# Hand-overs between the stages of a two-sequence transformer block: what stands at the beginning, at the end of each sequence's expert passes and ahead of attention

## What was changed

It touches six places. (1) TensorE runs four matmuls of a tile of ones into bank 7 at the start, before it waits for the constants. (2) The first sequence's x is loaded in two halves, and the first weight pair is loaded between them; the bias column b1 is loaded from ScalarE's queue instead of ahead of x; an up pass waits for its w1 parts alone, a down pass for the w2 parts. (3) y_out starts the first two of the four banks of y one unit earlier. (4) The second sequence's first two up passes, their gelu and their split stand ahead of the first one's qkv, which uses banks 2 to 5 now. (5) The squares, sums and norms stand in units 4 to 7 of their quads, not in every second unit. (6) In the first scores of attention two matmuls of the identity stand where later the product with v does.

```diff
@@ -256,6 +256,9 @@
         def setup_bank(m):
             return bank((4, 5, 6, 7, 3, 0, 1, 2, 2, 3, 0, 1)[m])
 
+        def qkv_bank(i):
+            return 2 + 2 * (i % 2)
+
         def x2_bank(w):
             return bank((2, 3, 6, 7)[w % 4])
 
@@ -272,6 +275,7 @@
         out_rows = out.rearrange("b l c -> (b l) c")
 
 
+        x_first = sem("x_first")
         x_in = [sem(f"x_in{b}") for b in range(NB)]
         const_in = sem("const_in")
         wproj_in = sem("wproj_in")
@@ -279,6 +283,7 @@
         bias_in = sem("bias_in")
         late_in = sem("late_in")
         consts_made = sem("consts_made")
+        ones_made = sem("ones_made")
         pool_step = sem("pool_step")
         setup_filled = sem("setup_filled")
         hi_out = sem("hi_out")
@@ -295,6 +300,7 @@
         act_passed = sem("act_passed")
         pool_passed = sem("pool_passed")
         raw_in = [sem(f"raw_in{i}") for i in range(2)]
+        w1_ready = sem("w1_ready")
         w_split = sem("w_split")
         w_part = sem("w_part")
         hid_made = sem("hid_made")
@@ -466,9 +472,9 @@
 
         @block.sync
         def _(sp):
-            def load_x(b):
-                sp.dma_start(x_tm[:, b * LT:(b + 1) * LT, :],
-                             a["x"][b].rearrange("(i p) c -> p i c", p=P)).then_inc(x_in[b], 16)
+            def load_x(i0, i1, done):
+                sp.dma_start(x_tm[:, i0:i1, :], a["x"].rearrange("b (i p) c -> p (b i) c", p=P)[:, i0:i1, :])\
+                    .then_inc(done, 16)
 
 
             chosen = {}
@@ -495,12 +501,11 @@
                 sp.dma_start(parts_d[b, k].rearrange("s p n -> p s n"), parts[u % 2][:].bitcast(F32))\
                     .then_inc(parts_out[u % 2], 16)
 
-            sp.dma_start(b1_col[:, 0:FC], col(a["sb1"]),
-                         allow_slow_non_contiguous=True).then_inc(b1_in, 16)
-            load_x(0)
-            for k in range(2):
-                load_pair(0, 0, k)
-            load_x(1)
+            load_x(0, LT // 2, x_first)
+            load_pair(0, 0, 0)
+            load_x(LT // 2, LT, x_in[0])
+            load_pair(0, 0, 1)
+            load_x(LT, TT, x_in[1])
             sp.dma_start(qkv_raw[:], a["w_qkv"].rearrange("(r p) c -> p r c", p=P)).then_inc(wproj_in, 16)
             sp.dma_start(proj_raw[:], a["w_proj"].rearrange("(r p) c -> p r c", p=P)).then_inc(wproj_in, 16)
             for k in range(2):
@@ -612,8 +617,8 @@
                 ins.then_inc(pool_step, 1)
                 pool.wait_ge(pool_step, steps[0])
 
+            pool.memset(ones[:], 1.0).then_inc(ones_made, 1)
             pool.memset(ident[:], 0.0)
-            pool.memset(ones[:], 1.0)
             pool.memset(tri[:], 1.0)
             pool.memset(wowr[:], 0.0).then_inc(wowr_base, 1)
             link(pool.memset(pick_row[:], 0.0))
@@ -650,7 +655,7 @@
                     pool.tensor_copy(w1h[k][:], r1)
                     pool.tensor_copy(w2h[k][:], r2).then_inc(w_part, 1)
                     pool.wait_ge(w_part, u + 1)
-                    pool.tensor_tensor(w1l[k][:], r1, w1h[k][:].bitcast(F32), ALU.subtract)
+                    pool.tensor_tensor(w1l[k][:], r1, w1h[k][:].bitcast(F32), ALU.subtract).then_inc(w1_ready, 1)
                     pool.tensor_tensor(w2l[k][:], r2, w2h[k][:].bitcast(F32), ALU.subtract)\
                         .then_inc(w_split, 1)
 
@@ -738,6 +743,7 @@
 
         @block.scalar
         def _(act):
+            act.dma_start(b1_col[:, 0:FC], col(a["sb1"]), allow_slow_non_contiguous=True).then_inc(b1_in, 16)
             for dst, src in ((cond_col[:, 0, :], a["cond"][:, 0:P].rearrange("b p -> p b")),
                              (cond_col[:, 1, :], a["cond"][:, P:C].rearrange("b p -> p b")),
                              (gate_rows[:], a["gate_w"].rearrange("(r p) e -> p r e", p=P)),
@@ -786,10 +792,10 @@
 
 
 
-            def gelu_quad(q, between=None, turns_from=None, setup=None):
-                for k in range(8):
-                    if between and k % 2 == 1:
-                        between(k // 2)
+            def gelu_quad(q, between=None, turns_from=None, setup=None, units=range(8)):
+                for k in units:
+                    if between and k >= 4:
+                        between(k - 4)
                     v = 8 * q + k
                     act.wait_ge(hid_made, v + 1)
                     after(act, h_split, v - 3)
@@ -804,17 +810,17 @@
             def qkv_to_sbuf(b):
                 for i in range(LT):
                     act.wait_ge(qkv_made, b * LT + i + 1)
-                    act.copy(qk_tm[b][:, i, :], bank(2 * i % 4))
-                    act.copy(v_tm[:, b * LT + i, :], bank((2 * i + 1) % 4)[:, 0:C]).then_inc(qkv_out, 1)
+                    act.copy(qk_tm[b][:, i, :], bank(qkv_bank(i)))
+                    act.copy(v_tm[:, b * LT + i, :], bank(qkv_bank(i) + 1)[:, 0:C]).then_inc(qkv_out, 1)
 
             def y_out(b):
 
-                act.wait_ge(unit_done, (b + 1) * 2 * 3 * FC)
                 if b == 0:
                     act.wait_ge(bias_made, 1)
                 after(act, normed, 4 * b)
                 for n in range(4):
                     t, c = n // 2, n % 2
+                    act.wait_ge(unit_done, (b + 1) * 2 * 3 * FC - 1 + t)
                     for x0, x1, r in CUTS[t]:
                         ins = act.activation(y_hi[:, c, 512 * t + x0:512 * t + x1], bank(4 + n)[:, x0:x1],
                                              ACT.Identity, bias=bias_col[:, c, b, r:r + 1])
@@ -827,6 +833,7 @@
             with act.Fori(2, QB) as q:
                 gelu_quad(q)
             y_out(0)
+            gelu_quad(QB, units=range(2))
             qkv_to_sbuf(0)
 
 
@@ -848,7 +855,7 @@
                 act.wait_ge(var_made, b + 1)
                 act.activation(ssum[:, :, 0:2 * H], ssum[:, :, 0:2 * H], ACT.Sqrt).then_inc(rooted, 1)
 
-            gelu_quad(QB, squares)
+            gelu_quad(QB, squares, units=range(2, 8))
             root(0)
             gelu_quad(QB + 1)
             gelu_quad(QB + 2, turns_from=0)
@@ -1139,11 +1146,11 @@
                     gate_biases()
 
 
-            def split_quad(q, between=None, turns_from=None, setup=None):
-                for k in range(8):
+            def split_quad(q, between=None, turns_from=None, setup=None, units=range(8)):
+                for k in units:
                     v = 8 * q + k
-                    if between and k % 2 == 1:
-                        between(k // 2)
+                    if between and k >= 4:
+                        between(k - 4)
                     dve.wait_ge(gelu_done, v + 1)
                     after(dve, unit_done, v - 3)
                     cuts = CUTS[k % 2]
@@ -1216,8 +1223,9 @@
                                   parts[w // 2 % 2][:, 0, c].bitcast(F32), ALU.subtract).then_inc(part_lo, 1)
 
             y_out(0)
+            split_quad(QB, units=range(2))
             dve.wait_ge(qkv_made, LT)
-            split_quad(QB, lambda n: sum_squares(0, n))
+            split_quad(QB, lambda n: sum_squares(0, n), units=range(2, 8))
             mean_squares(0)
             split_quad(QB + 1, lambda n: norm(0, n))
             split_quad(QB + 2, turns_from=0)
@@ -1461,6 +1469,9 @@
         @block.tensor
         def _(pe):
 
+            pe.wait_ge(ones_made, 1)
+            for n in range(4):
+                pe.matmul(bank(7), ones[:], wide(ones[:], 1, 4), start=(n == 0), stop=(n == 3))
             pe.wait_ge(consts_made, 1)
 
             def fill(m):
@@ -1534,8 +1545,11 @@
                         pe.wait_ge(wproj_in, 32)
                     fill(5 + k)
 
-            pe.wait_ge(x_in[0], 16)
             for m in range(4):
+                if m == 0:
+                    pe.wait_ge(x_first, 16)
+                elif m == 2:
+                    pe.wait_ge(x_in[0], 16)
                 fill(m)
 
 
@@ -1549,7 +1563,7 @@
 
                 j, t = k // 2, k % 2
                 if t == 0:
-                    pe.wait_ge(w_split, (v - k) // 2 + j + 1)
+                    pe.wait_ge(w1_ready, (v - k) // 2 + j + 1)
                 after(pe, gelu_done, v - 3)
                 s = slice(512 * t, 512 * t + 512)
                 for c in range(CK):
@@ -1561,6 +1575,8 @@
             def down(b, v, k, first, last):
 
                 j, t = k // 2, k % 2
+                if t == 0:
+                    pe.wait_ge(w_split, (v - k) // 2 + j + 1)
                 pe.wait_ge(h_split, v + 1)
                 for c in range(CK):
                     s = slice(c * P, (c + 1) * P)
@@ -1578,10 +1594,15 @@
                         turn_qk(turns_from + k // 2, q, k)
                         down(b, 8 * q + k, k, first and k < 2, last and k >= 6)
                         pe.wait_ge(part_lo, turns_from + k // 2 + 1)
+                    if b and first and k < 2:
+                        pe.wait_ge(qkv_out, LT - 1)
                     if k < 6:
                         up(b, 8 * q + k + 2, k + 2)
                     elif not last:
```

(26 more changed lines are left out.)

## The program it belongs to

```python
# expert layer: shared MLP plus the best 2 of 4 experts, chosen per sequence
gate_in = concat([mean over all, over two pairs of thirds])      # of the sequence
w_be    = top-2 of softmax((gate_in @ gate_w + gate_b) * (1 + scale) + shift), normalized
for e in range(4):
    y   = gelu(x @ ew1[e] + eb1[e]) @ ew2[e] + eb2[e]            # 256 -> 1024 -> 256
    out = out + w_be[:, e] * mask[e] * y                         # mask: thirds of the sequence
out = out + gelu(x @ sw1 + sb1) @ sw2 + sb2
# attention, 16 heads of 16
q, k, v = split(out @ w_qkv.T); q, k = rms_norm(q), rms_norm(k)
y = softmax(q @ k.T * 16 ** -0.5) @ v
y = y - sum(y * Vn) * Vn                                         # Vn = v / |v|
x = x + y @ w_proj.T
# then: a scan over the tokens, and a routed FFN with 8 experts, added to x
```

## The kernel as it stood

| | us |
|---|---|
| median of 3 executions (lowest to highest) | 859.57 (859.18 to 861.54) |
| the profiled execution: own time / span | 859.6 / 857.8 |
| TensorE busy | 781.5 (91%) |
| ScalarE busy | 526.1 (61%) |
| VectorE busy | 465.8 (54%) |
| GpSimd busy | 249.7 (29%) |
| one matmul of an up pass (x_lo, w1h), mean | 0.395 |
| one matmul of a down pass (hl, w2h), mean | 0.389 |
| one exponential tile, mean | 1.082 |

### One profiled run, no edit

How to read it: one execution, slowest core, us unless ns; L and a number is a source line. 1 busy time by engine, 2 the same in 40 slices (tenths; PEclk the granted TensorE clock), 3 DMA queues, 4 the chain that set the end, 5 groups by cost and what they waited for, 6 DMA issues and landing times.

```text
span 857.8 us, 13362 instructions
## 1 busy us (share of the span) xinstructions
PE 781.5 (91%) x4432; PEld 515.6 (60%) x4432; DVE 465.8 (54%) x826; ACT 526.1 (61%) x699; POOL 249.7 (29%) x310
## 2 busy tenths in 40 slices
PE   5999999898999988898999999998889699999995
PEld 4878888776777876223222222223645488888884
DVE  4787666279767650534111201202447569999994
ACT  4432222453232235988999999997345168888883
POOL 5344444223433402300000000100001437776762
PEclk9999999999999999889999999999998899999999
DMA  8131111001233027035640541300179641111100
GB/s 239 25 71 54 50 49 48 27 12 38 95 102 124 25 45 103 1 80 142 123 68 7 73 73 23 50 0 1 49 252 377 202 155 48 51 50 52 30 11 1
DMA packets 52658, 64.87 MB, mean 76 GB/s; under 512 B 15873, under 2 KB 43913, under 8 KB 52620
## 3 DMA queue, kind: packets, MB, share of 16 engines
q1 hardware_dynamic: 47700, 58.06, 26.4%
q0 software_dynamic: 3312, 6.31, 2.4%
q10 hardware_dynamic: 1608, 0.02, 0.1%
HBM read 51.52 MB, written 15.60 MB: 78 GB/s over the span
## 4 chain that ended last, share of the span: by engine, by line
PE 63%; ACT 14%; DVE 11%; issue 9%; DMA 1%; DVEq 1%; ACTq 1%; POOL 0%; SPq 0%; POOLq 0%
PE psum L1545 42%; ACT pexp L869 9%; PE psum L1692 8%; PE psum L1680 4%; DVE w_lo L1426 2%; PE psum L1892 2%; PE psum L1743 1%; ACT w_hi L951 1%; DVE yT L1250 1%; PE psum L1643 1%; DVE hl L1009 1%; DVE hh L1152 1%; DMA raw<-in_L_cond_sw 1%; PE psum L1807 1%; PE psum L1793 1%
## 5 line engine op out<-in xcount | busy, mean ns | idle before, releaser
L869 ACT ACTIVATE pexp<-psum 128x1024 f32<-128x1024 f32 x256 | 237.9, 1082 | 15.9 <-PE psum L1680 15.9
L797 ACT ACTIVATE hid<-psum,b_col 128x512 f32<-128x512 f32 x96 | 66.1, 689 | 163.4 <-PE psum L1545 110.1
L1692 PE MATMUL psum<-pexp,v_ones 128*32 128x512 f32 x1024 | 139.6, 618 | 17.8 <-ACT pexp L869 10.8
L1152 DVE TENSOR_SCALAR hh<-hid,scale_col 128x341 fp32r<-128x341 f32 x192 | 72.6, 419 | 70.2 <-ACT hid L797 50.4
L1680 PEld LDWEIGHTS psum<-q_stack,k_stack 48*128 48x128 f32 x512 | 39.8, 188 | 113.9 <-ACT pexp L869 97.2
L1680 PE MATMUL psum<-q_stack,k_stack 48*128 48x512 f32 x512 | 97.1, 455 | 9.3 <-ACT pexp L869 4.9
L1009 DVE SCALAR_TENSOR_TENSOR hl<-hid,scale_col,hh 128x341 fp32r<-128x341 f32 x192 | 95.9, 541 | 3.4
L1545 PE MATMUL psum<-hh,w2h 128*128 128x512 f32 x192 | 76.3, 398 | 4.1 <-DVE hl L1009 3.9
L1545 PE MATMUL psum<-x_hi,w1h 128*128 128x512 f32 x192 | 78.0, 406 | 1.7 <-ACT v_tm L808 0.9
L1545 PE MATMUL psum<-x_lo,w1h 128*128 128x512 f32 x192 | 75.8, 395 | 0.0
L1545 PE MATMUL psum<-x_hi,w1l 128*128 128x512 f32 x192 | 75.7, 394 | 0.0
(11 more groups left out here) (266 smaller groups left out, 1481.7 us busy)
## 6 DMA issues: line engine op xcount, KB each, us to landing
w_all<-in_L_ffn_W SPq DMA_DIRECT2D x16, 1024.0 KB, 12.5
raw<-in_L_cond_ew SPq DMA_DIRECT2D x32, 256.0 KB, 3.1
parts_d<-parts SPq DMA_DIRECT2D x8, 1024.0 KB, 5.0
q_stack<-parts_d SPq DMA_DIRECT2D x48, 128.0 KB, 4.6
k_stack<-parts_d SPq DMA_DIRECT2D x48, 128.0 KB, 7.2
raw<-in_L_cond_sw SPq DMA_DIRECT2D x16, 256.0 KB, 3.3
x_tm<-in_x SPq DMA_DIRECT2D x2, 1024.0 KB, 8.4
x_d<-x_tm SPq DMA_DIRECT2D x2, 1024.0 KB, 5.0
```

Of the source, the lines that this page charges most:

```text
L797: act.activation(hid[k % 4][:], bank(k % 4), ACT.Gelu_apprx_tanh, bias=b1_col[:, bass.ds(4 * q + k // 2, 1)]).then_inc(gelu_done, 1)
L869: act.activation(pexp[mt % 2][:, 2 * j:2 * j + 2, 512 * h:512 * h + 512], psum[:, 2 * r:2 * r + 2, :], ACT.Exp, scale=D ** -0.5)\
L1152: ins = dve.tensor_scalar(hh[k % 4][:, x0:x1], hid[k % 4][:, x0:x1], w[r], None, ALU.mult)
L1692: ins = pe.matmul(psum[VW * j:VW * j + VW, 6 + h, :], v_ones[i][:, mt, j, :], pexp[mt % 2][:, j, 512 * h:512 * h + 512], start=(mt == 0), ...
```

## On the chip

New time over old: 0.985, so faster.

The changed kernel takes 848.08 us (846.06 to 850.07, four executions) against 860.46 us (859.18 to 861.54): a ratio of 0.985, with a 95% interval of 0.9831 to 0.9869. The profiled execution took 846.91 us, its span is 845.2 us. TensorE is busy for 780.4 us of it (781.5 before), although the dummies alone are 6.75 us at the start and 2.25 us in attention.

What follows compares the result with a forecast made beforehand. Up to about 336 us TensorE, with fixed work, sets the end, so removed gaps and slow-clock stretches count. 4 + 3.7 + 1.3 + 2 + 1 = 12 us gives 847.6, taken as 848 us, range 844 to 853.

Steps and rivals of the forecast that it cites:

- beginning: Program start to first down pass: half loads, w1-only wait and warm matmuls bring it from 19.98 to near 16, 4 us.
- first hand-over: Ahead of the first qkv and in the next quads: 3.7 us from gap and wait, 1.3 us from the lead.
- second hand-over: Ahead of the second sequence's qkv: y by halves takes 1.4 of the 2.72 us gap, perhaps 0.6 us of slow clock.
- attention's start: First scores of attention: two dummies fill TensorE's waits against a granted clock of 0.75, winning 1 of some 2 us lost.
- the lead behind it: Quads after the first qkv: hidden tiles split during qkv give them a head start, counted at 1.3 us.
- The 2.71 us gap and the 0.95 us wait: At the first qkv: two up passes (2.8 us) fill the gap and the wait falls away, 3.7 us.
- The further 1.3 us: Quads after the first qkv: gain from hidden tiles split early, after bunched squares and norms give some back.
- the busy VectorE that the forecast saw: Quads after the first qkv: 2.6 of 25 us were idle while VectorE was busy for 23.3.
- the bunching, which the forecast also charged: Same quads: squares and norms in units 4 to 7 give back some of the lead, no separate size given.
- The clock behind it: Second sequence's qkv: part of the slow clock behind the gap perhaps goes too, 0.6 us.

## Looking back

### Why the time fell as it did, and where the forecast's terms missed

**Main cause.** TensorE sets the end up to the attention, and the change takes idle stretches of TensorE away where one stage hands over to the next, together with the slow clock that such stretches bring behind them. Two undoings show it. With y read out whole again, the gap ahead of the second sequence's qkv went from 1.40 back to 2.78 us, the qkv matmuls ran at a granted clock of 0.86 instead of 1.00 and took 2.7 us longer, and the kernel took 852.25 us instead of 848.08. With the second sequence's first two up passes put back behind the first one's qkv, 2.25 us of gap and wait came back, the clock was down behind a later stall (1.6 us, perhaps by chance), and the kernel took 852.22 us. That it is the idling and not the late data was shown by filling that same gap with two dummy matmuls: y came as late, and qkv ran at 1.00 again.

**The sum was right, its terms less so.** The forecast took 12 us from the time, down to 848; the medians give 860.46 - 848.08 = 12.4. By stage, forecast and trace: beginning 4 and 2.6, first hand-over 5.0 and 4.3, second hand-over 2.0 and 2.8, attention's start 1.0 and 2.2 us, and 1.0 us more behind that, which the forecast did not have. The kinds of gain were foreseen; that the sum was met to half a microsecond is luck, because two terms too high and two too low cancel.

**The beginning was set too high.** The forecast put the first down pass "near 16" on the ground that half loads, an earlier w1 and a warm TensorE bring the first up pass forward, with the table load and the split behind it left as they are. It came at 17.42. The gelu began 3.0 us earlier (13.70 against 16.69), 1.0 us short of the 4, and the step that failed is the one behind it: VectorE, which had been free before, was still at the gate's region weights until 15.0. Its split of the first hidden tile then took 2.35 us, about as long as in the kernel before (2.52). The chain had gone from TensorE to VectorE, and it goes back to the second half of x, which VectorE splits first: issued behind the first weights, that half was there at 9.22 us, while all of x was there at 8.12 in the kernel before. Hence the dummies at the start bought little: without them, transposes and the first up matmuls ran at half rate (0.63 us each), and yet the first down pass came at 17.89, against 17.42 to 17.78 in the five kernels in which the dummies kept the up matmuls fast; the time was 848.61 us. The loads and the w1 wait brought the rest of the gain.

**The first hand-over's gaps vanished as forecast, the lead behind it was worth little.** The 2.71 us gap and the 0.95 us wait, 3.7 us, are gone from the trace. The further 1.3 us, expected because hidden tiles are split ahead of time, were mis-sized: the stage gave 0.6 us beyond the 3.7, and the stalls in the next two quads only went from 1.84 + 1.33 = 3.17 to 2.29 + 0.68 = 2.97 us. What sets the long stall is a chain between two quads: last sum on VectorE, square root on ScalarE, load of the gelu table (1.28 us), gelu, split. VectorE works without a pause up to that sum (15.42 of the 15.60 us ahead of it), so the busy VectorE that the forecast saw is part of this chain. The lead moved the chain and TensorE alike: with the two up passes put back behind qkv, the square root and the end of the stall both came 3.03 us later, and the stall was as long (2.31 us). Spreading the sums over the quads instead of bunching them left the time at 848.6 us and won 0.6 us of the trace at most, so the bunching, which the forecast also charged, costs hardly anything. That table load of 1.28 us agrees with the Trainium skill, page "ScalarE activation tables: per-element evaluation and per-set limits", section "What a function is on this engine", which puts two functions of different sets one such load, 1283 ns, apart.

**The second hand-over was set too low.** The gap shrank by 1.32 us as forecast (1.4). The clock behind it was put at 0.6 us and gave 1.47: the 96 matmuls of qkv ran at 1.00 instead of 0.92. In the run with y whole the same fall cost 2.7 us, so this term is between 1.5 and 2.7 us, and the forecast worked its 0.6 us out from no row. The Trainium skill, page "TensorE: Matmul & The Clock Gate", section "Part 1: The HAM clock gate (the "warmup" mystery)", says that the throttled state is the default and that activity releases it; the run with dummies in the gap agrees, with 1.00 against 0.86.

**Attention's start was set too low.** One of some two lost microseconds was expected back, because the two dummies stand ahead of the next scores. They held nothing up that mattered: ScalarE did its twenty exponentials up to the square root without a pause, and 2.2 us were won up to there. Taking the dummies out alone gave the granted clock of 0.74 and ScalarE's gap of 0.92 us back and cost 1.7 us in that stretch. Another 0.97 us came behind the square root. There is no edit in that stretch, and over the kernels run here it took between 12.57 and 14.23 us. Yet it took 12.57 to 12.62 us in the five that read y by halves, and 13.55, 13.66 and 14.23 us in the three that read it whole, one trace each. So whether this microsecond is chance or the change's is not shown.

**What stays open.** Why VectorE's first split takes 2.35 us in the changed kernel and 2.52 in the one before, but 1.72 us in the run without dummies at the start, was not isolated. Nor was it tried to move the gate's work behind the split, or the square root to a place where no gelu waits for it. The loads and the w1 wait were not undone, so their shares in the beginning are not known.

### What to carry to other kernels

Where TensorE sets the end, count the gap at a hand-over twice: the gap itself, and what the clock does to the matmuls behind it. Fill it with work that is due anyway (here two up passes whose inputs were ready) and only where there is none with dummies, and put dummies where TensorE pauses and the next stage needs its rate, not where another engine ends the wait. Before crediting a lead to a stretch in which an engine looks busy, follow the chain through it: a stall that hangs on one dependent chain, such as sum, square root, table load, gelu, is not shortened by a lead that moves the chain and the engine waiting for it alike.

### What the runs showed of the hardware

Idle time of TensorE does not lead to the slow clock every time, even at the same length. Behind gaps of 1.30 to 1.41 us ahead of qkv the clock stayed at 1.00 in every run that had one. Behind the stall of 2.29 to 2.31 us in the second sequence's quads it stayed up in five runs: from the matmul that ends this stall to the one that ends the next took 20.37 to 20.39 us in each. In the sixth, with the up passes behind qkv, that took 21.98 us, with 0.76 in the windows. The gap of 2.71 us ahead of the first qkv in the kernel before cost nothing, that of 2.72 us ahead of the second cost 1.5 us, and one of 2.78 us in the run with y whole 2.7 us. Behind the square root in attention, after 2.56 or 2.57 us of idling, the clock was down for a time in every run (0.75 to 0.87 up to the next transposes). These windows of the changed kernel and of the run with y whole and busy gap, from the square root to the next transposes, have the same work in them:

```profile
348.90:361.50 12.60, 9.89 (x61) 2.45 (x59) 6.39 (x5) 12.02 (x15) 0.00 (x0) 0.86 0.00 0
```

```profile
350.90:365.10 14.20, 11.39 (x60) 2.73 (x58) 6.38 (x5) 12.17 (x14) 0.00 (x0) 0.76 0.00 0
```

So a microsecond or two of difference between kernels can come from a stretch in which their programs are the same, and marks of each stage tell it apart where the end time can't. Here the three longest of eight belong to the kernels that read y whole; why is open.

The column of the granted clock doesn't tell everything, either. The window of the changed kernel over the start dummies reads 1.00:

```profile
0.00:7.82 7.82, 6.75 (x10) 2.86 (x11) 0.11 (x2) 1.30 (x2) 2.75 (x19) 1.00 0.71 178
```

Yet eight pieces of dummy took 6.75 us there, 0.84 us each, where four such pieces in the busy gap later took 1.88 us, 0.47 each. Without dummies the first eight transposes took 1.94 us instead of 1.04, and their window reads 1.00 as well:

```profile
4.80:7.00 2.20, 1.94 (x8) 1.57 (x8) 0.00 (x0) 1.44 (x2) 0.00 (x0) 1.00 0.93 251
```

At the start of the program it is the length of the matmuls, not the column, that shows the half rate.
